# A decoder layer on one core: layer norm in two wide GpSimd passes, both token mixings on VectorE, every engine's order written anew

**Trace summary.** One profiled execution on the slowest core, in us unless ns is written; L12 is line 12 of the kernel. 1 busy time (PEld: TensorE's weight loads), 2 busy tenths in 40 slices (PEclk: granted clock), 3 DMA queues, 4 the chain that ended last, 5 costly groups with the idle time before them and its releaser, 6 DMA issues.

```text
span 880.4 us, 31487 instructions
## 1 busy us (share of the span) xinstructions
PE 676.6 (77%) x13293; PEld 555.9 (63%) x13293; DVE 465.6 (53%) x815; ACT 439.7 (50%) x667; POOL 456.8 (52%) x709
## 2 busy tenths in 40 slices
PE   2357765879778788879688877979898979887683
PEld 2345654667657677668567665868686767665462
DVE  6675353647545456547455454747575656451410
ACT  3042543646546475637455454737574746544230
POOL 7213533255646465755636564565756545644415
PEclk9677887989879799979889798979998989885655
DMA  4753555456545556654656555574757563323000
GB/s 118 98 89 60 104 153 95 139 95 152 96 104 128 108 130 126 140 114 119 96 128 121 106 112 107 139 115 126 129 154 118 133 104 96 101 62 101 10 25 12
DMA packets 86077, 93.81 MB, mean 107 GB/s; under 512 B 16034, under 2 KB 76532, under 8 KB 82868
## 3 DMA queue, kind: packets, MB, share of 16 engines
q1 hardware_dynamic: 85940, 91.81, 49.6%
HBM read 53.32 MB, written 37.40 MB: 103 GB/s over the span
## 4 chain that ended last, share of the span: by engine, by line
PE 44%; DMA 19%; POOL 10%; DVE 8%; issue 8%; SPq 7%; ACT 4%; POOLq 0%; DVEq 0%; ACTq 0%
DMA ck_stack<-ck_scr 14%; PE csums L509 6%; PE proj L302 5%; POOL xn L931 5%; DMA qk_stack<-qk_scr 4%; PE score_exp L494 4%; PE proj L324 4%; SPq L779 4%; PE score_max L368 3%; PE proj L528 3%; PE proj L537 3%; ACT cprobs L1179 2%; PE proj L468 2%; PE sums L433 2%; PE score_max L381 2%
## 5 line engine op out<-in xcount | busy, mean ns | idle before, releaser
L1455 DVE TENSOR_REDUCE cneg_max<-score_max 128x8 f32<-128x616 f32 x128 | 102.0, 797 | 123.4 <-PE score_max L478 123.1
L1179 ACT ACTIVATE cprobs<-score_exp 77x1024 f32<-77x1024 f32 x128 | 129.8, 1014 | 63.3 <-PE score_exp L494 61.7
L931 POOL TENSOR_SCALAR xn<-x,mean,root 128x128 f32<-128x128 f32 x192 | 151.3, 803 | 6.5 <-POOL root L923 6.2
L1455 DVE TENSOR_REDUCE neg_max<-score_max 128x8 f32<-128x1024 f32 (+1 forms) x96 | 117.0, 1219 | 44.2 <-PE score_max L381 27.1
L1179 ACT ACTIVATE probs<-score_exp 128x1024 f32<-128x1024 f32 x96 | 98.0, 1021 | 41.2 <-PE score_exp L399 34.0
L908 POOL TENSOR_TENSOR both<-stats 128x8 f32<-128x8 f32 x48 | 10.2, 212 | 191.1 <-DVE stats L1387 191.1
L478 PE MATMUL score_max<-ck_stack,cq_stack 51*128 51x77 bf16 x1024 | 44.0, 211 | 61.6 <-DMA ck_stack<-ck_scr 58.5
L509 PE MATMUL csums<-cprobs,cv_heads 77*32 77x128 f32 x2048 | 88.2, 303 | 2.5 <-ACT cprobs L1179 2.5
L478 PEld LDWEIGHTS score_max<-ck_stack,cq_stack 51*128 51x128 bf16 x1024 | 27.8, 102 | 76.8 <-DMA ck_stack<-ck_scr 62.6
L302 PE MATMUL proj<-ident,xn 128*128 128x128 f32 x192 | 37.7, 327 | 45.1 <-POOL xn L931 36.7
L494 PE MATMUL score_exp<-cq_stack,ck_stack 53*77 53x128 bf16 x1024 | 60.7, 242 | 11.5 <-ACT cprobs L1179 5.9
(11 more groups left out here) (142 smaller groups left out, 1435.9 us busy)
## 6 DMA issues: line engine op xcount, KB each, us to landing
qk_stack<-qk_scr SPq DMA_DIRECT2D x32, 384.0 KB
cq_stack<-cq_scr SPq DMA_DIRECT2D x64, 192.0 KB, 4.1
qk_stack<-qk_scr SPq DMA_DIRECT2D x32, 256.0 KB
ck_stack<-ck_scr SPq DMA_DIRECT2D x64, 122.7 KB
qk_scr<-q_parts SPq DMA_DIRECT2D x16, 384.0 KB, 2.8
qk_scr<-k_parts SPq DMA_DIRECT2D x16, 384.0 KB, 2.9
cq_scr<-cq_parts SPq DMA_DIRECT2D x16, 384.0 KB, 3.4
x<-in_x_dram SPq DMA_DIRECT2D x16, 256.0 KB, 3.3
```

What stands on the lines that cost most here:

```text
L931: nc.gpsimd.tensor_scalar(xn[n][:, b, :], src[:, b, :], mean[n][:, b:b + 1], root[n][:, b:b + 1], ALU.subtract, ALU.mult).then_inc(ln_out[ ...
L1179: nc.scalar.activation(dst, src, ACT.Exp).then_inc(exp_done, 1)
L1455: nc.vector.tensor_reduce(dst, src, AX_X, ALU.max, negate=True).then_inc(max_taken, 1)
```

**Starting point.**

| what | value |
|---|---|
| time, median of 3 runs | 890.24 us |
| lowest and highest | 882.71 and 890.93 us |
| the profiled execution: its own time | 882.54 us |
| the profiled execution: span from first to last instruction | 880.4 us |
| mean granted TensorE clock, share of full speed | 0.842 |
| busy: PE, DVE, ACT, POOL | 676.6, 465.6, 439.7, 456.8 us |

**Task.**

```
x = x + self_attention(layernorm(x))          # 16 heads of 8, each token sees the last 64 tokens
x = x + cross_attention(layernorm(x), ctx)    # 16 heads of 8, masked keys get -100, biases on q, k, v, out
x = x + channel_mix(layernorm(x))
```

```
xr = mu_r * y + (1 - mu_r) * y_prev
xk = mu_k * y + (1 - mu_k) * y_prev
channel_mix = sigmoid(xr @ W_r.T) * (square(relu(xk @ W_k.T)) @ W_v.T)
```

**Modification.** Three edits and a new order:

1. `norm_of` no longer issues four instructions of 128x128 that subtract and multiply at once. It issues two `tensor_tensor` instructions over the whole 128x512 tile: the first subtracts the mean (broadcast along the channels), the second multiplies by the root. The first waits for the moments, the second for the root and, by the new semaphore `ln_centred`, for the first. Consumers wait for one count per quad where they waited for four. `add_bias` and `add_y`, which overwrite the source, wait for the first pass only.
2. `mix_r` leaves POOL (two instructions) and becomes one DVE instruction of the form that `mix_k` has. `step_tokens` also waits for it.
3. `divide` waits for its own last result before it writes the reciprocal.
4. `step` of PE, SP, POOL, ACT and DVE is written anew. SP's first loads are reordered. The two set-ups of PE and ACT both stand in step 1.

```diff
             def norm_of(n, src, turned, q):
                 if q:
                     pool.wait_ge(turned, q)
+                pool.wait_ge(ln_moments[n], 6 * q + 6)
+                nc.gpsimd.tensor_tensor(xn[n][:, :, :], src[:, :, :],
+                                        mean[n][:, :].unsqueeze(2).to_broadcast([P, QB, D]), ALU.subtract)\
+                    .then_inc(ln_centred[n], 1)
                 pool.wait_ge(ln_root[n], q + 1)
-                for b in range(QB):
-                    nc.gpsimd.tensor_scalar(xn[n][:, b, :], src[:, b, :], mean[n][:, b:b + 1], root[n][:, b:b + 1],
-                                            ALU.subtract, ALU.mult).then_inc(ln_out[n], 1)
+                pool.wait_ge(ln_centred[n], q + 1)
+                nc.gpsimd.tensor_tensor(xn[n][:, :, :], xn[n][:, :, :],
+                                        root[n][:, :].unsqueeze(2).to_broadcast([P, QB, D]), ALU.mult)\
+                    .then_inc(ln_out[n], 1)
...
             def step_tokens(q):
                 if q:
                     pool.wait_ge(mix_k_ready, q)
+                    pool.wait_ge(mix_r_ready, q)
...
-            def mix_r(q):
...
-                nc.gpsimd.tensor_scalar(mixed[:, 0], x_step[:, :, :], mu[:, 0:1], None, ALU.mult).then_inc(mix_r_scaled, 1)
-                pool.wait_ge(mix_r_scaled, q + 1)
-                nc.gpsimd.tensor_tensor(mixed[:, 0], mixed[:, 0], xeT[:, :, 0:T], ALU.add).then_inc(mix_r_ready, 1)
...
+            def mix(q, m, multiplied, ready):
...
+                nc.vector.scalar_tensor_tensor(out=mixed[:, m], in0=x_step[:, :, :], scalar=mu[:, m:m + 1],
+                                               in1=xeT[:, :, 0:T], op0=ALU.mult, op1=ALU.add).then_inc(ready, 1)
+
+            def mix_k(q):
+                mix(q, 1, fk_made, mix_k_ready)
+
+            def mix_r(q):
+                mix(q, 0, fr_made, mix_r_ready)
```

The new order of SP, whole:

```diff
             def step(s):
+                if live(s, 3):
+                    load_ctx(s - 3)
+                if live(s, 7):
+                    store_y(s - 7)
+                if live(s, 2):
+                    load_self(s - 2, 0)
+                if live(s, 5):
+                    load_cross_shift(s - 5, 0)
+                if live(s, 4):
+                    store_cq(s - 4)
+                if live(s, 2):
+                    load_self(s - 2, 1)
...
+                if live(s, 5):
+                    load_cross_shift(s - 5, 1)
+                if live(s, 4):
+                    store_ck(s - 4)
                 if live(s, 0):
                     load_x(s)
                 if live(s, 4):
+                    load_cq(s - 4, 0)
+                if live(s, 2):
+                    load_shift(s - 2, 0)
+                if live(s, 4):
+                    load_ck(s - 4, 0)
+                if live(s, 1):
+                    store_q(s - 1)
+                    store_k(s - 1)
+                if live(s, 4):
                     load_cq(s - 4, 1)
+                    load_ck(s - 4, 1)
                 if live(s, 2):
                     load_shift(s - 2, 1)
```

More of the change, by code:

```diff
@@ L196, in decoder_layer @@
         ln_root = [sem(f"ln_root{n}") for n in range(3)]
+        ln_centred = [sem(f"ln_centred{n}") for n in range(3)]
         ln_out = [sem(f"ln_out{n}") for n in range(3)]
@@ L594, in step @@
                     project_q(s - 1)
+                    project_k(s - 1)
+                if s == 1:
+                    set_up_cross()
+                    set_up_rest()
+                if live(s, 2):
+                    max_lower(s - 2, 0)
+                if live(s, 5):
+                    cross_scores(s - 5, 0, 0)
+                    attend_cross(s - 5, 0, 2)
+                if live(s, 3):
+                    turn_att(s - 3)
+                if live(s, 2):
+                    max_upper(s - 2, 0, 0)
                 if live(s, 5):
@@ L626, in step @@
[L626 to L627 removed]
+                    turn_xc(s - 3)
                 if live(s, 5):
                     cross_scores(s - 5, 1, 1)
[L630 to L638 removed]
```

555 lines of the change are left out of this document (250 added, 305 removed).

**Forecast.** PE, busiest but not full, was taken to wait in a loop through load_x and the late ck load, plus instruction gaps. 880.4 - 17 (ten periods) - 12 (filling) = 851 us span, plus 2: 853 us, range 800 to 895.

**Outcome.** New time over old: 0.925, so faster.

The changed kernel takes 830.8 us (median of 4 runs, 815.3 to 839.0) against 886.5 us for the kernel before on the same chip. The ratio is 0.925 with a 95% interval of 0.911 to 0.940: faster. It is lower than that of the two medians (0.937), since it leaves out the two slower runs of the changed kernel (836.7 and 839.0 us). The forecast was 853 us in a range of 800 to 895, its own part of that 830 to 872. So direction and range held, the median lies at the lower end of the forecast's own part, and the gain was about twice what the sum made: 56 us by the medians against 29. The profiled execution took 815.3 us, its span is 812.5, and it is the quickest of the four; its terms are therefore compared with those of the profiled execution before, and the 68 us between those two spans are more than a usual run gains.

A forecast was written before the change was run, and what follows sets the result against it.

The forecast's parts named there:

- its own part: The forecast's main case, without the rivals: 853 us, range 830 to 872, all faster, chance 0.47.
- The gaps' count and price: PE pauses with releaser "issue", taken for waits for instruction transfers: left at 0.7 a period, 7.1 us each, 5.0 us.
- The third rival: PE's gaps double as both qk_stack loads go out beside its densest stretch: 910 us, slower, chance 0.15.
- the first rival: PE's gaps go away in a steadier order: a period is 41 us, the time 804 us, chance 0.20.
- The loop: project_o, add_x1, SP's load_x and ck loads, landing, cross_max, next project_o: 40.4 us new; 41 with joints, 1.7 less.
- The late ck load it only moves: SP still issues ck after load_x waits for add_x1; the new order mainly removes waits for xn and qk_stack.
- PE's wait for ck still the largest DMA wait, 1 to 3 us a period: Sign that the forecast is right: PE still waits for ck_stack more than for any other DMA.
- The line laid end to end: PE's new step at full clock, its pieces added without waits: 39.3 us, against 37.4 busy in the good period.
- The edits: Two-pass norm and mixings on DVE: nothing by themselves in a full step; 2 to 3 us once at the end.
- A pass: One of the norm's two POOL instructions: 1.27 us taken from L973, two passes 2.5 us (2.1 to 3.4).
- The shared port: DVE and POOL exclude each other on SBUF: a mixing could wait out one POOL instruction, a period grow up to 1 us.
- Filling and end: Three periods before 215 us: 4 us less each, 12 together; the end after the last project_o: 0 (7 either way).

The follow-up runs named there:

- experiment 4: The changed kernel with each qk_stack half load cut from 768 KB to 128 KB from the second quad on: 754.4 us, 0.855 of the kernel before.
- experiment 9: The kernel before, old order, with each qk_stack half load cut from 768 KB to 128 KB from the second quad on: 788.6 us, ratio 0.897.
- 6: The changed kernel with each self load (qk_stack) sent in three pieces, other DMAs between them: 796.5 us, 0.905 of the kernel before.
- 5: The changed kernel with the store of cq cut from 768 KB to 128 KB from the second quad on: 825.8 us, 0.94 of the kernel before by medians.
- 7: The changed kernel with the store of cq issued behind the second self load: 833.5 us, 0.943 of the kernel before.
- experiment 3: The kernel before in its old order, with the two-pass norm and mix_r on DVE behind mix_k: 0.999 of the kernel before.
- experiment 2: The changed kernel in its new order, with the old four-instruction norm and mix_r on POOL: 857.3 us, 0.971 of the kernel before.

**Why the prediction was right where it was, and wrong where it was.**

**What the gaps are.** The forecast took them for PE waiting for a transfer of instructions. The counts of matmuls between the ends of two gaps bear that out. The windows of the changed kernel between such ends:

```profile
293.40:404.00 110.60, 100.49 (x2222) 83.41 (x2221) 72.92 (x132) 72.02 (x111) 63.32 (x94) 0.98 0.63 138
404.00:451.00 47.00, 39.91 (x869) 33.17 (x873) 27.34 (x50) 27.69 (x42) 22.99 (x35) 0.90 0.63 134
...
496.40:546.80 50.40, 44.47 (x988) 36.89 (x988) 32.64 (x59) 30.15 (x47) 25.91 (x38) 0.97 0.65 136
546.80:620.60 73.80, 66.47 (x1480) 55.40 (x1480) 47.97 (x85) 48.72 (x75) 41.02 (x60) 0.96 0.60 136
```

2222, 869, 988 and 1480 are 18, 7, 8 and 12 times 123.3 to 124.1. The kernel before gives the same unit: 1604, 864 and 741 matmuls, that is 13, 7 and 6 times 123.4 to 123.5, between the ends of its gaps at 299.5 and 390.3, 249.5 and 299.5, 493.7 and 542.3 us. A matmul comes with a weight load, so the unit is some 247 instructions and a few others; and the 13293 matmuls of the page over the 107 transfers of the earlier trace rows are 124.2. The gaps sit where PE crosses from one 16.4 KB transfer of its program to the next (a block, below). The Trainium skill ("Advanced Engine Details and Errata", section "ISA Cache") gives lines of 16 KB or 256 instructions, and both numbers of this trace agree with it.

At one crossing, from PE's timeline in the changed kernel (what stands in brackets is the idle time ahead and its releaser):

```profile
616.88 0.21 PE L478 MATMUL score_max<-ck_stack,cq_stack 51*128 51x77 bf16 x2
620.65 0.38 PE L478 MATMUL score_max<-ck_stack,cq_stack 51*128 51x77 bf16 x6 [3.55 <-issue]
```

A run of eight like matmuls is cut after the second.

The transfers themselves stand in the trace. The longest gap of the ten periods, at 445.71, in the DMA view: first from PE's stop to 447.49, then from there to 449.54.

```profile
DMA packets 111, 0.23 MB, mean 131 GB/s; under 512 B 33, under 2 KB 90, under 8 KB 90
q1 hardware_dynamic: 111, 0.23, 95.7%
...
q8 instruction: 1, 0.02, 6.2%
```

For 1.8 us no packet of instructions is there, but 111 - 90 = 21 packets of 8 KB are, a size that among the data only the self loads have (96 in each load of 768 KB). Then comes one packet of instructions, from 447.50 to 449.53, and PE goes on at 450.93. The other six gaps are alike: the packet starts between 0.5 us before PE's stop and 0.6 us after it, with 5 to 11 packets of 8 KB in flight, takes 1.3 to 2.2 us, and PE goes on 1.3 to 1.9 us after its end. At the shorter pauses of the ten periods (0.7 to 1.8 us) the packet starts 0.8 to 2.5 us ahead of the stop. So what makes a gap is a transfer of instructions that starts late.

Not every crossing is a gap: between 293.4 and 404.0 there are 17 that cost at most 1.6 us. That they cost more where the self loads are in flight is shown by experiments 4 and 9 (gaps gone), 6 (fewer and shorter) against 5 and 7 (not touched). Why a transfer of instructions starts late beside these loads, and which crossing is hit, was not tried and stays open. That the spread of the changed kernel's runs (815 to 839 us) is the spread of its gaps is likely, and only argued.

**The gaps' count and price.** The count was forecast as 0.7 in a period and is 0.7; that it is seven again, in one profiled execution of each kernel, has some luck in it. The third rival (they double) and the first (they vanish) did not come; the first is what experiment 4 makes by force, and it is worth more there than the rival gave it (754 us; the first rival had 804). The price was mis-sized: 7.1 us was carried over, 4.3 came. The gap itself is nearly the same, 26.1 / 7 = 3.7 us after 4.0. What shrank is the rest, 3.1 to 0.6: a bad period's clock was 0.83 to 0.90 and is now 0.92 to 0.96, for in the old order PE stood a second time in the same period, for ck. That second part is argued from the rows. The share of the smaller price: 7 x (7.1 - 4.3) = 20 us of the 50.

**The loop, the step that failed.** "The late ck load it only moves", with a landing of 8.5 us and 40.4 us around, was wrong in its price; the gap-free periods are 39.7, and PE hardly waits for ck. The chain of the changed kernel in the gap-free period, and SP's timeline there:

```profile
337.61 0.91 PE proj L468 x8
...
338.54 0.70 DVE x L1490
...
350.88 0.25 PE score_max L478 x8
...
377.18 0.91 PE proj L468 x8
```

```profile
343.57 0.74 SPq L798 DMA_DIRECT2D ck_stack<-ck_scr  x2
...
356.05 1.07 SPq L767 DMA_DIRECT2D qk_stack<-qk_scr  x3
```

From the end of `project_o` (338.52) to the end of issuing (344.31) are 5.8 us, forecast 5.1. From the first `cross_max` of the half (350.88) to the end of the next `project_o` (378.09) are 27.2, forecast 26.8. Both held. But ck had 344.31 to 350.88 to land, 6.6 us, and PE did not wait: 8.5 was too long. The rows for 8.5 came from an order in which the self load is issued 2.65 us behind ck; here it follows 12.5 us behind, and experiment 9 shows in the old order what the load behind is worth, 6.3 against 8.7 us. Not every large transfer behind ck does this: the store of q, 384 KB, is issued 0.8 us behind it here. The forecast saw the two loads and their places and took the landing for a property of the load. With 6.5 in place of 8.5 the loop is 39.5, no longer than PE's own work: the period is PE's. "PE's wait for ck still the largest DMA wait, 1 to 3 us a period" failed with it.

**PE's own length.** The line laid end to end, 39.3 us, is 0.4 below the gap-free periods and 1.0 above the 38.3 of experiment 4. The gap-free periods still hold short crossings: the period from 337.61 has pauses with "issue" of 0.49, 1.07 and 0.38 us in the middle of runs of like matmuls. The work costed at full clock was right to 3%.

**The edits.** That they give nothing by themselves was right (experiment 3). That the order alone decides was not: without the edits it loses more than half of its gain (experiment 2), because POOL's old instructions do not fit between what it now has to deliver. The forecast had checked the new order with the new edits only. A pass was costed by L973 (1.27) and took 1.04, as L981 does; L1004, an addition without a broadcast operand, took 1.27 in the kernel before too, so the broadcast was no reason to go by L973; POOL's period became 23.0 us, forecast 22.8; its total 373 (380), DVE's 475 (484).

**The shared port.** The rule that made a mixing cost up to a whole POOL instruction more did not bite in the changed kernel: 0.74 us, near the 0.69 of L1525. The kernel before shows why, in POOL's and DVE's timeline around two of its mixings:

```profile
253.61 0.73 DVE L1517 SCALAR_TENSOR_TENSOR mixed<-x_step,mu,xeT 128x512 f32<-128x512 f32 x1
...
725.43 1.27 POOL L973 TENSOR_TENSOR x<-x,out_bias 128x512 f32<-128x512 f32 x1
725.58 1.67 DVE L1517 SCALAR_TENSOR_TENSOR mixed<-x_step,mu,xeT 128x512 f32<-128x512 f32 x1
```

At 253.61 POOL is idle and the mixing takes 0.73 us. At 725.58 POOL's `add_bias` (L973) began 0.15 us earlier, and the mixing ends 0.55 us after it. All 16 mixings go by this: the nine that begin while `add_bias` runs take 1.22 to 1.67 us and end 0.55 us after it, the other seven 0.73 to 0.75. The mean of 0.93 in experiment 3 is made in the same way, by its `mix_k` alone. In the changed kernel no POOL instruction over 128x512 runs beside a mixing; experiment 2, which puts POOL's `mix_r` back there, has 1.06 (L1513). The Trainium skill ("SBUF — State Buffer", section "SBUF: two separate sides") has DVE with two SBUF operands and a GpSimd instruction that reads SBUF exclude each other, and the mixings beside `add_bias` agree with it. Those beside `mix_r` in experiment 2 agree less: most take 1.15 us and end 0.35 us before it does. The forecast's 0.7 to 1.7 us for a mixing was right at both ends; what it lacked was a look at what POOL does at that place of the new order.

**Filling and end.** The filling gave 6 of the 12 us, as far as the cut at `project_o` lets it be compared. The forecast named the waits for `qk_stack`, and these are gone (14.2 us), like those for `ck_stack` (13.6); but the waits for `xn`, which it had not costed, rose from 12.0 to 25.2 us, and PE ran at a lower clock there. The end gave 4.6 where 0 stood, within its bounds of 7; its clock rose from 0.60 to 0.74.

By terms, then: the loop's landing makes 41 - 39.7 = 1.3 us a period, 13 us over ten; the price of the gaps 20 us; the two together the 33 us by which the ten periods beat the forecast. Added up from the trace over the ten periods, the 49.8 us are 30.2 of waiting and 21.3 of busy time, less 1.7 that neither sum holds: PE's waits fall from 77.7 to 47.5 us (those for `ck_stack` from 39.0 to nothing, those with "issue" up from 30.3 to 36.8), and the same matmuls keep it busy for 378.0 us in place of 399.3 at a clock of 0.96 in place of 0.89.

**What to carry to other kernels.**

An idle stretch with no releaser in the middle of a run of like instructions is a sign of instructions that were not there: count the instructions between two of them, and if the counts are multiples of one block, look for the packets of instructions and the large loads in flight at those crossings and send these loads in pieces, where their users can wait (here 2 to 3% of the time). The landing of a load is no property of the load: a larger one issued 2 or 3 us behind it cost it a quarter of its time here, so lay out the order by what follows an urgent load, and by the distance from the last use of a single buffer to its next first use. An edit that takes time off an engine with slack shows nothing until an order needs that slack; cost such edits with the order, and the order without them.

**What the runs showed of the hardware that was not expected.**

- PE crosses some 107 blocks of its program; a crossing costs nothing or up to 1.9 us mostly, and 2.8 to 6.6 us at some that fall beside large loads into SBUF. The packet of instructions itself takes 0.9 to 2.4 us; at the long gaps it starts late. Taking 640 of 768 KB off these loads made the program 62 to 76 us (new order) and some 93 us (old order) shorter, with all of PE's instructions still there.
- A load of two transfers of 123 KB landed in 6.3 us instead of 8.7 when the load issued 2 to 3 us after it was 128 KB instead of 768.
- A DVE instruction over two SBUF tiles of 128x512 took 0.73 us alone and up to 1.67 where POOL's `add_bias` had begun before it; it ended 0.55 us after that one, each of nine times.
- An elementwise POOL instruction over 128x512 with an operand broadcast in its innermost dimension takes 1.04 us, no more than L981 without a broadcast, while L973, with a bias broadcast over the sequences, and L995, with no broadcast, take 1.27. What makes the difference is not shown.
- Float32 matmuls of 512 columns keep PE as long busy as four times as many of 128 columns (36.5 and 37.0 us for `project_q` and `project_k` of all quads): width by itself gains nothing here.
